# An attention block with a mixture of experts: the expert stage without a barrier, x buffers given back after the split, and another order for the first and last block

## The chip, the cores and the metric

The kernel runs on one core of a Trainium2 chip. The metric is the device time of one execution in microseconds; smaller is better. A profile is taken of one execution, and its times are counted from the first instruction.

## The reference

The input x is 8192 tokens (4 x 2048) of 512 numbers, float32. Two layers follow each other, each with a layer normalisation in front and its input added behind.

```python
x = x + attn(layernorm(x))     # 16 heads of 32
x = x + ffn(layernorm(x))      # 8 experts, the best 2 per token

# attn: the head axis is the sequence axis, so each token attends over its own 16 heads
Q, K, V = (proj(W, b) for ...)                       # n, h, s, d
scores = einsum('nqhd,nkhd->nhqk', Q, K) / sqrt(32)
out = einsum('nhql,nlhd->nqhd', softmax(scores), V)
out.reshape(n, s, e) @ Wo.T + bo                     # rows of heads and tokens are mixed here

# ffn
gate = softmax(x @ Wg); top_val, top_idx = top_k(gate, 2)
top_w = top_val / (sum(top_val) + 1e-9)
out = sum over the two chosen experts e of top_w * (x @ We[e])
```

## The kernel before

**Mixing stage** (`mixing_stage`). The 8192 tokens go through in 16 blocks of 512 (`NB`). Each engine runs its own instruction list, written out by hand: `blocks(engine, iteration)` calls `iteration(b)` for b = 0 to 16, and in it the work of three blocks is interleaved: block p = b + 1 is normalised, transposed and projected to q, k and v (`project`, 12 chunks `o`: 0 to 3 are q, 4 to 7 k, 8 to 11 v), block b attends, and block r = b - 1 is routed. Block 0 is projected ahead of the loop. Semaphores order the engines; every engine executes its list in order, and SyncE (SP) issues the plain DMAs in order.

- Products are exact to float32 by splitting each factor into a rounded upper part and a remainder: three products for one (`PRODUCTS`). ScalarE makes the upper parts, VectorE subtracts for the lower ones.
- q, k and v go from PSUM (`pr`, two banks) by `evacuate` (ScalarE) to `outs`, by SyncE to a scratch in HBM and back in another layout (`store`, `load`). k comes back into `kdi`. How the tokens of a block are ordered along a row of `outs` is the choice of `evacuate`.
- Block b attends in two halves u. `scores` (TensorE) multiplies two tokens at a time, four products side by side in the four column strips `c`, each with token `tok` of q as the stationary and `tok` of k as the moving operand. `maxima`, `shift` and `sums` (VectorE), `exponentials` (ScalarE), `weights` (GpSimd) make the softmax in `wts`; `transpose_weights` turns it, three strips of it are put on `diag` by ScalarE and one by GpSimd (`put`), and `times_v` multiplies with v. `upper_a` and `lower_a` split the result, `project_out` applies Wo, `add` adds x, which gives x1 in `x2`; `store_x1` writes it to `out`.
- Routing of block r: `variances2`, `root2`, `apply2` normalise into `xn2`; `transpose2` and `keep_chunk` turn it, `logits` and `score_experts`, `gate_exponentials` and `choose` choose two experts; `count_chosen` and `find_places` give each chosen pair a row in the list of its expert, and `dispatch` (GpSimd) scatters the rows of `xn2` to `xs_scratch` in eight indirect DMAs. `apply2` waits until the dispatch of the block before has landed. `lg` and `rk`, where logits and counts are made, lie in the banks of the scores.
- Spare tiles: `spare0`, a tile of zeros that lies in the memory of `wts`, is stored by SyncE to the spare rows of `out` and to eight spare tiles of `xs_scratch` behind the loads of block 0. The first `shift`, which is the first to write `wts`, waits for these nine stores (L712). At the end SyncE writes a pad tile behind each expert's list.
- The experts' weights are loaded during the last blocks; `upper_expert` and `lower_expert` split them. When the last block is placed, `make_tables` (VectorE) computes for each of 136 tiles its first row (`tile_row`), its expert (`tile_expert`) and whether it is the first of its expert (`tile_new`). Then four `lower_expert` follow, and the stage's block of code ends with a barrier of all engines.

**Expert stage** (`experts_stage`), a block of code of its own. 8192 x 2 pairs fill between 128 and 135 tiles of 128 rows; `E_TILES` is 136, and the tiles behind the last real one are empty, each counted as new. Per tile: SyncE loads 128 rows of x (`load_x`, L1246, eight buffers `xin`, named s_ex_x in the profile); TensorE transposes them (L1325), three tiles ahead of the products; ScalarE takes the upper part (L1287), VectorE the weight and the lower part (`split`, L1295 to L1301, for tile T + 4 right behind the scaling of tile T); TensorE makes 12 products (L1340); VectorE scales (L1309) into one of four buffers `yout` (s_ex_y); GpSimd scatter-adds the rows to `out` (L1275). Three of its waits:

```python
sp.wait_ge(added[r % U], s * (16 * UE // U) + 16 * (r // U + 1))   # L1250: x buffer is free once its tile's add has landed
dve.wait_ge(added[r % U], s * (16 * UE // U) + 16 * (r // U))      # L1307: yout buffer is free
pool.wait_ge(added[(r - d) % U], s * (16 * UE // U) + 16 * uses + new * 16)   # L1271, d = 1 to 3
```

The last makes the first tile of an expert wait until all adds before it have landed, as they can go to the same rows; in the first step of eight tiles every tile waits so (L1274).

## Time and profile before

| | us |
|---|---|
| runs: median of 3 (lowest, highest) | 1562.7 (1562.63, 1565.04) |
| the profiled execution: its time | 1558.32 |
| its span, first to last instruction | 1556.5 |
| TensorE busy with products | 1420.7 (91%) |
| VectorE, ScalarE, GpSimd busy | 905.1 (58%), 554.7 (36%), 477.0 (31%) |
| DMA | 276.12 MB, mean 177 GB/s |

Busy shares are means over stages with different limits: the projections and the attention of the blocks fill the first 960 us, the routing of the last block and the hand-over some 100, the expert stage the rest. In the profile PE is TensorE, PEld its weight loads, DVE VectorE, ACT ScalarE, POOL GpSimd, SP or SPq SyncE. A row of a timeline merges instructions of one line that follow each other; `[9.28 <-DMA ...]` behind it is the idle time of the engine before it and what ended it, "issue" meaning nothing that the profile shows. Ends of products are modelled.

### The profile page before, as it was taken

How to read it: one execution, taken by the hardware profiler on the slowest of the kernel's cores; microseconds unless marked ns; L12 is line 12 of the kernel's file. 1: busy time of each engine (PE TensorE's matmuls, PEld its weight loads, DVE VectorE, ACT ScalarE, POOL GpSimd, SP SyncE). 2: the span in 40 equal slices, each digit the busy share in tenths (PEclk: the TensorE clock that was granted, in tenths of full speed). 3: DMA queues.
4: the chain of work that ended last, by engine and by line, in shares of the span. 5: the costliest groups of instructions: out<-in, count | busy, mean ns of one | idle time of the engine just before them, and what ended most of it. 6: DMA issues, size and time to landing. Idle time of an engine off the chain costs nothing. (4 is left out here: it accounts for less than half of the span.)

```text
span 1556.5 us, 31110 instructions
## 1 busy us (share of the span) xinstructions
PE 1420.7 (91%) x10496; PEld 1149.2 (74%) x10497; DVE 905.1 (58%) x2059; ACT 554.7 (36%) x838; POOL 477.0 (31%) x335
## 2 busy tenths in 40 slices
PE   6789999999999999999999998518899999999995
PEld 5568888888888888888888887416677877877874
DVE  5257576586586686676676765774344444444442
ACT  3244354354363453453554543521111111111110
POOL 2020322322322322322322322322444444434443
PEclk9989999999999999999999999858999999999998
DMA  6755756757657657666666667735788888879785
GB/s 228 191 148 171 199 165 221 203 163 232 191 164 233 190 169 228 194 177 213 192 187 210 183 178 225 251 141 114 134 146 157 155 152 157 149 137 163 142 161 83
DMA packets 206744, 276.12 MB, mean 177 GB/s; under 512 B 15024, under 2 KB 113712, under 8 KB 204080
## 3 DMA queue, kind: packets, MB, share of 16 engines
q1 hardware_dynamic: 176816, 204.94, 45.9%
q0 software_dynamic: 29824, 69.75, 23.1%
q8 instruction: 70, 1.15, 0.3%
q14 instruction: 34, 0.28, 0.1%
HBM read 133.27 MB, written 141.36 MB: 176 GB/s over the span
## 5 line engine op out<-in xcount | busy, mean ns | idle before, releaser
L1047 PE MATMUL p_pr<-s_xT,s_w_split 128*128 128x512 f32 x2304 | 557.7, 398 | 17.4 <-ACT s_outs L497 14.4
L1047 PEld LDWEIGHTS p_pr<-s_xT,s_w_split 128*128 128x128 f32 x2304 | 429.8, 190 | 115.2 <-ACT s_outs L497 14.8
L1340 PE MATMUL s_fo<-s_w_hi,s_ex_xT 128*128 x1088 | 381.4, 413 | 4.6 <-issue 4.6
L1275 POOL DMA_INDIRECT out<-s_ex_y,s_ex_x x136 | 211.7, 1556 | 297.1 <-issue 178.0
L1340 PEld LDWEIGHTS s_fo<-s_w_hi,s_ex_xT 128*128 128x128 f32 x1088 | 209.9, 193 | 51.7 <-issue 8.5
L1287 ACT CAST s_ex_xT<-s_tp 128x512 fp32r<-128x512 f32 x136 | 79.8, 587 | 417.3 <-PE s_tp L1325 417.3
L634 POOL TENSOR_TENSOR s_wts<-s_wts,s_total 128x1024 f32<-128x1024 f32 x32 | 76.8, 2399 | 467.1 <-DVE s_total L728 467.1
L1340 PE MATMUL s_fo<-s_w_lo,s_ex_xT 128*128 x544 | 217.1, 399 | 0.0
L1309 DVE TENSOR_SCALAR s_ex_y<-s_fo,s_weight 128x512 f32<-128x512 f32 x136 | 102.1, 751 | 183.4 <-PE s_fo L1340 183.4
L657 POOL DMA_INDIRECT xs_scratch<-s_xn,s_slot x128 | 128.0, 1000 | 216.1 <-DVE s_slot L855 173.9
L1094 PE MATMUL p_gp<-s_wo,s_a_split 128*128 128x512 f32 x768 | 179.6, 390 | 4.4 <-DVE s_a_split L751 4.4
L1094 PEld LDWEIGHTS p_gp<-s_wo,s_a_split 128*128 128x128 f32 x768 | 144.1, 188 | 34.8 <-DVE s_a_split L751 4.9
L759 DVE TENSOR_TENSOR s_x<-p_gp,s_x 128x512 f32<-128x512 f32 x64 | 55.7, 871 | 150.3 <-PE p_gp L1094 150.3
L1325 PE MATMUL s_tp<-s_ident,s_ex_x 128*128 128x128 f32 x544 | 84.7, 280 | 47.8 <-DMA s_ex_x<-xs_scratch 47.8
L1325 PEld LDWEIGHTS s_tp<-s_ident,s_ex_x 128*128 128x128 f32 x544 | 68.0, 143 | 69.9 <-DMA s_ex_x<-xs_scratch 36.1
L1340 PEld LDWEIGHTS s_fo<-s_w_lo,s_ex_xT 128*128 128x128 f32 x544 | 105.7, 194 | 18.5
L506 ACT ACTIVATE s_outs<-p_pr,s_bias 128x256 f32<-128x256 f32 x128 | 54.3, 476 | 163.2 <-PE p_pr L1047 163.2
L521 ACT COPY s_diag<-s_wtsT 32x1024 f32<-32x1024 f32 x96 | 102.1, 1063 | 20.4 <-DVE s_wtsT L737 19.3
L1063 PE MATMUL p_sc<-s_kdi,s_q 128*32 128x128 f32 x2048 | 91.6, 324 | 3.2 <-DVE s_wts L716 3.2
L1298 DVE TENSOR_TENSOR s_ex_xT<-s_tp,s_ex_xT 128x512 fp32r<-128x512 f32 x136 | 93.0, 684 | 0.0
L497 ACT ACTIVATE s_outs<-p_pr,s_bias 128x256 f32<-128x256 f32 x128 | 59.8, 527 | 88.4 <-PE p_pr L1047 88.3
L1063 PEld LDWEIGHTS p_sc<-s_kdi,s_q 128*32 128x32 f32 x2048 | 78.4, 182 | 16.9 <-issue 13.4
(121 smaller groups left out, 1348.7 us busy)
## 6 DMA issues: line engine op xcount, KB each, us to landing
s_ex_x<-xs_scratch SPq DMA_DIRECT2D x136, 260.0 KB, 3.3
s_xin<-x SPq DMA_DIRECT2D x16, 1024.0 KB, 5.1
q_scratch<-s_outs SPq DMA_DIRECT2D x64, 256.0 KB, 3.0
s_q<-q_scratch SPq DMA_DIRECT2D x64, 256.0 KB, 4.8
k_scratch<-s_outs SPq DMA_DIRECT2D x64, 256.0 KB, 2.9
s_kdi<-k_scratch SPq DMA_DIRECT2D x64, 256.0 KB
v_scratch<-s_outs SPq DMA_DIRECT2D x64, 256.0 KB, 3.3
s_x<-x SPq DMA_DIRECT2D x64, 256.0 KB
```

Of the source, the lines that this page charges most:

```text
L521: op = nc.scalar.copy(diag[on, :, c, :], wtsT[on])
L634: pool.tensor_tensor(wts[:, :, :, :], wts[:, :, :, :], total[:, :, :].unsqueeze(2).broadcast_to([P, PAIRS, H, NG]), ALU.mult).then_inc(wts ...
L657: pool.indirect_dma_start(xs, bass.IndirectOffsetOnAxis(slot[:, t, k:k + 1], 0), xn2[:, t, :], None).then_inc(listed, 16)
L1047: mm = pe.matmul(pr[:, o % 2, :], w_split[:, sp_, w, c, f:f + P], xT[:, mp, c, :], start=(n == 0), stop=(n == 3 * C - 1))
L1063: mm = pe.matmul(sc[c * W:(c + 1) * W, t * NA:(t + 1) * NA, :], qst[:, :, :].rearrange("p h (g o) -> p o (h g)", g=NG)[:, tok, :], kdi[:, ...
L1094: mm = pe.matmul(gp[:, tau, :], a_split[:, s_, c, 8 * tau:8 * tau + 8, :].rearrange("p h m -> p (h m)"), wo[:, m_, c, :], start=(k == 1), ...
L1275: pool.indirect_dma_start(out, bass.IndirectOffsetOnAxis(xin[:, r, X_ROW:X_ROW + 1].bitcast(U32), 0), yout[:, r % U, :], None, compute_op= ...
L1287: nc.scalar.copy(xT[:, r % U, 0], tp[:, r % U]).then_inc(xT_hi, 1)
L1298: dve.tensor_tensor(xT[:, r % U, 1], tp[:, r % U], xT[:, r % U, 0].bitcast(F32), ALU.subtract).then_inc(xT_lo, 1)
L1309: dve.tensor_scalar(yout[:, r % U, :], fo[:, r % U, :], weight[:, r % U:r % U + 1], None, ALU.mult).then_inc(y_done, 1)
L1325: mm = pe.transpose(tp[:, r % U, c, :], xin[:, r, c * P:(c + 1) * P], ident[:, :])
L1340: mm = pe.matmul(fo[:, r % U, :], xT[:, r % U, s_, c, :], w.rearrange("p e m -> p (e m)"), start=(k == 0), stop=(k == 3 * C - 1))
```

## The change

- The expert stage runs in the same block of code as the mixing stage, without the barrier. Its PSUM tiles lie over those of the mixing stage. Each engine goes on when its own list ends; SyncE waits for tables, pads and scatters, TensorE for the tables and the last uses of PSUM. VectorE subtracts the lower parts of experts 2 and 3 behind the tables, those of 4 and 5 behind the first four splits, GpSimd those of 6 and 7 behind the last dispatch. A product of the first eight tiles waits for its expert's lower part.
- A buffer of x is given back when its tile is split. The destination rows, which lie in x, are copied to `row_of` for that. There are 135 tiles.
- `spare0` lies in the memory of `xn2`, and its stores go out behind the load of k of block 0. `apply2` of block 0 waits for them.
- `root1(1)` stands behind the ninth evacuation of block 0, before behind the fifth.
- In the last block ScalarE, VectorE and TensorE follow orders of their own (`final_iteration`, and a branch in TensorE's `iteration`); one strip of `diag` is put by VectorE there; the gates of the last two blocks use the banks of `pr`. Behind the last block `lower_expert` 0 and 1 take the places of 2 and 3, one of which moves ahead of `score_experts`.
- k's tokens are stored in another order: the four strips' tokens of one step lie 64 bytes apart, before 8.

```diff
-E_TILES = TOK * TOPK // P + NE
+E_TILES = TOK * TOPK // P + NE - 1
...
+        self.ex_tp = ps_lent("ex_tp", [P, EU, C, P])
+        self.sc = ps("sc", [P, PAIRS, W])
+        self.pv = ps("pv", [P, OCT, NC, W])
+        self.ex_fo = ps_lent("ex_fo", [P, EU, BANK])
+        self.pr = ps("pr", [P, 2, BANK])
+        self.gp = ps("gp", [P, 2, BANK])
...
-        self.spare0 = lent("spare0", [P, XW])
...
+        self.spare0 = lent("spare0", [P, XW])
         self.xn2 = sb("xn2", [P, TPB, XW])
...
+    def gate_banks(r):
+        if isinstance(r, int) and r >= NB - 2:
+            return pr[:, 0, 0:P], pr[:, 1, 0:RK]
+        return flat[:, 0:P], flat[:, BANK:BANK + RK]
...
+        def store_spares():
+            sp.wait_ge(spare0_set, 2)
+            sp.dma_start(out[TOK:TOK + P, :], mem.spare0[:, 0:E]).then_inc(spare0_out, 16)
+            for i in range(SPARE_TILES):
+                sp.dma_start(xs[NE * CAP + i * P:NE * CAP + (i + 1) * P, :], mem.spare0[:, :]).then_inc(spare0_out, 16)
...
             load(p, 1)
+            if b == -1:
+                store_spares()
...
         sp.wait_ge(listed, 16 * TPB * TOPK * NB)
+        sp.wait_ge(tb, T_STEPS)
...
-                    to.rearrange("p (o c g) -> p o c g", c=NC, g=NG),
-                    frm.rearrange("p (o g c) -> p o c g", c=NC, g=NG), ACT.Identity, bias=bias[:, o:o + 1])
+                    to.rearrange("p (x c m) -> p x c m", x=NA * NU, c=NC),
+                    frm.rearrange("p (x m c) -> p x c m", x=NA * NU, c=NC), ACT.Identity, bias=bias[:, o:o + 1])
...
+        def final_iteration(b, r):
+            root2(r)
+            exponentials(b, 0)
+            keep_chunk(r, 0)
+            keep_chunk(r, 1)
+            keep_chunk(r, 2)
+            keep_chunk(r, 3)
+            for c in range(NC - 1):
+                put(b, 0, c)
+            exponentials(b, 1)
+            gate_exponentials(r)
+            upper_a(b, 0)
+            put(b, 1, 0)
+            put(b, 1, 1)
+            upper_expert(0)
+            upper_a(b, 1)
+            upper_expert(1)
+            upper_expert(2)
+
...
         def last_iteration(r):
-            upper_expert(2)
             root2(r)
             upper_expert(3)
-            upper_expert(4)
             for c in range(C):
                 keep_chunk(r, c)
             gate_exponentials(r)
-            for e in range(5, NE):
+            for e in range(4, NE):
                 upper_expert(e)
...
             if o == C:
                 act.wait_ge(wo_in, 16)
                 nc.scalar.copy(wo[:, 0], mem.raw_o[:, :, :]).then_inc(wo_hi_done, 1)
+            if o == 2 * C:
                 root1(1)
...
+            if known(b) and b == NB:
+                for e in range(NE - POOLS, NE):
+                    pool.wait_ge(we_hi, e + 1)
+                    pool.tensor_tensor(
+                        mem.w_lo[:, e], mem.w_raw[:, e], mem.w_hi[:, e].bitcast(F32), ALU.subtract).then_inc(we_lo_pool, 1)
...
-            if known(b) and b == 0 and u == 0:
-                dve.wait_ge(spare0_out, 16 * (1 + SPARE_TILES))
-            else:
+            if not (known(b) and b == 0 and u == 0):
...
-            if not (known(r) and r == 0):
+            if known(r) and r == 0:
+                dve.wait_ge(spare0_out, 16 * (1 + SPARE_TILES))
+                dve.memset(xn2[:, :, X_EXPERT + TOPK:XW], 0.0).then_inc(xn2_set, 1)
...
+        def final_iteration(b, r):
+            add(r, 1, 0)
+            add(r, 1, 1)
+            statistics2(r, 2)
+            statistics2(r, 3)
+            variances2(r)
+            maxima(b, 0)
+            shift(b, 0)
+            apply2(r)
+            sums(b, 0)
+            transpose_v(b, 0)
+            transpose_weights(b, 0)
+            maxima(b, 1)
+            shift(b, 1)
+            score_experts(r)
+            sums(b, 1)
+            choose(r)
+            lower_a(b, 0)
+            transpose_weights(b, 1)
+            on = slice((NC - 2) * W, (NC - 1) * W)
+            dve.wait_ge(wtsT_done, NB * NU)
+            dve.tensor_copy(diag[on, :, NC - 2, :], wtsT[on]).then_inc(diag_dve, 1)
+            transpose_v(b, 1)
+            find_places(r)
+            add_bias(b, 0)
+            add_bias(b, 1)
+            lower_a(b, 1)
+            add(b, 0, 0)
+            add(b, 0, 1)
+            statistics2(b, 0)
+            statistics2(b, 1)
 
         def last_iteration(r):
...
             apply2(r)
+            lower_expert(0)
             dve.memset(mem.spare[:, :], 0.0).then_inc(spare_set, 1)
-            lower_expert(2)
             dve.wait_ge(spare_set, 1)
             dve.wait_ge(late_in, 16)
             dve.tensor_copy(mem.spare[:, X_ROW:X_ROW + 1].bitcast(U32), LATE.of(mem.late, "spare_row")).then_inc(spare_set, 1)
+            lower_expert(1)
             score_experts(r)
             choose(r)
-            lower_expert(3)
             find_places(r)
             dve.wait_ge(pl, NB * P_STEPS)
             dve.tensor_copy(mem.pad_row[:, :], base[:, :]).then_inc(pads_ready, 1)
             make_tables()
-            for e in range(4, NE):
+            dve.wait_ge(tb, T_STEPS)
+            for e in range(2, NE - POOLS - 2):
                 lower_expert(e)
 
...
-                    tok = u * (NC * OCT) + t * NC + c
+                    q_token, k_token = u * (NC * OCT) + t * NC + c, u * (NC * OCT) + c * OCT + t
                     mm = pe.matmul(
                         sc[c * W:(c + 1) * W, t * NA:(t + 1) * NA, :],
-                        qst[:, :, :].rearrange("p h (g o) -> p o (h g)", g=NG)[:, tok, :],
-                        kdi[:, :, :, :].rearrange("p a h (o g) -> p o (a h) g", g=NG)[:, tok],
+                        qst[:, :, :].rearrange("p h (g o) -> p o (h g)", g=NG)[:, q_token, :],
+                        kdi[:, :, :, :].rearrange("p a h (o g) -> p o (a h) g", g=NG)[:, k_token],
                         start=True, stop=True)
...
-                if known(b) and b == NB:
-                    pe.wait_ge(shift_done, NB * NU)
+                if known(r) and r >= NB - 2:
+                    pe.wait_ge(out_done, NB * OUTS)
                 else:
...
+            if known(b) and b == NB - 1:
+                scores(b, 0, 0, OCT)
+                scores(b, 1, 0, OCT)
+                for c in range(C):
+                    transpose2(r, c)
+                    if c % 2 == 1:
+                        logits(b, r, c - 1)
+                        logits(b, r, c)
+                times_v(b, 0)
+                count_chosen(r)
+                project_out(b, 0)
+                times_v(b, 1)
+                project_out(b, 1)
+                return
...
+    row_of = sb("row_of", [P, UE])
...
+    def exists(s, r, ahead):
+        return not isinstance(s, int) or s * UE + r + ahead < E_TILES
...
+        def tile(s, r, first):
+            if exists(s, r, UE):
+                sp.wait_ge(both_done, s * (2 * UE) + 2 * r + 2)
+                carry_wait(sp, carried)
+                load_x(s + 1, r)
...
+                out, bass.IndirectOffsetOnAxis(row_of[:, r:r + 1].bitcast(U32), 0), yout[:, r % U, :], None,
+                compute_op=ALU.add).then_inc(added[r % U], 16)
...
+            dve.tensor_copy(row_of[:, r:r + 1], xin[:, r, X_ROW:X_ROW + 1]).then_inc(both_done, 1)
...
+        for r in range(U):
+            split(0, r)
+        for e in range(4, NE - mixed["POOLS"]):
+            lower_weight(e)
+        for e in range(mixed["POOLS"]):
+            dve.wait_ge(mixed["we_lo_pool"], e + 1)
+            dve.sem_inc(mixed["we_lo"], 1)
+        tiles(dve, tile)
...
+            if first:
+                pe.wait_ge(mixed["we_lo"], e + 1)
...
+        pe.wait_ge(mixed["shift_done"], NB * NU)
+        pe.wait_ge(mixed["pl"], NB * mixed["P_STEPS"])
+        pe.wait_ge(mixed["tb"], mixed["T_STEPS"])
+        for r in range(U - 1):
+            transpose(0, r, True)
+        tiles(pe, tile)
```

## Rows read from the trace of the kernel before

**Rows 1.** stretches of the run: us, busy us of each engine (instructions), granted clock, DMA share, GB/s

```profile
98.00:960.00 862.00, 860.70 (x7520) 699.41 (x7513) 574.49 (x1294) 405.29 (x619) 226.43 (x170) 1.00 0.65 194
...
960.00:1060.00 100.00, 40.00 (x443) 30.09 (x442) 70.72 (x159) 36.51 (x37) 23.95 (x20) 0.72 0.60 194
...
1104.00:1531.00 427.00, 405.76 (x1954) 329.41 (x1955) 199.66 (x489) 71.59 (x122) 192.10 (x124) 0.98 0.84 152
```

**Rows 2.** waits from 0 to 100 us: engine, tile, line, releaser: total us, times, longest

```profile
DVE s_wts L716 <- DMA xs_scratch<-s_spare: 17.0, 1, 17.0
```

**Rows 3.** TensorE in the first block: start us, us, instructions, idle time before and its releaser

```profile
17.28 20.93 PE L1047 MATMUL p_pr<-s_xT,s_w_split 128*128 128x512 f32 x84
...
41.30 15.46 PE L1047 MATMUL p_pr<-s_xT,s_w_split 128*128 128x512 f32 x60 [3.08 <-ACT s_outs L499]
...
84.70 5.00 PE L1047 MATMUL p_pr<-s_xT,s_w_split 128*128 128x512 f32 x12 [14.36 <-ACT s_outs L497]
```

**Rows 4.** SyncE's DMA issues behind the first block's loads

```profile
66.03 3.78 SPq L459 DMA_DIRECT2D out<-s_spare  x1
...
69.85 4.71 SPq L461 DMA_DIRECT2D xs_scratch<-s_spare  x8
```

**Rows 5.** TensorE, times_v of one block and scores of the next (u of 1)

```profile
886.76 1.96 PE L1079 MATMUL p_pv<-s_diag,s_v 128*32 128x128 f32 x64
...
918.80 2.62 PE L1063 MATMUL p_sc<-s_kdi,s_q 128*32 128x128 f32 x64
```

**Rows 6.** last block to expert stage, GpSimd, in order of time

```profile
997.70 1.02 POOL L657 DMA_INDIRECT xs_scratch<-s_xn,s_slot  x1 [7.85 <-DVE s_slot L855]
...
1007.11 0.98 POOL L657 DMA_INDIRECT xs_scratch<-s_xn,s_slot  x1 [8.39 <-issue]
```

**Rows 7.** the same stretch, VectorE

```profile
1017.54 1.92 DVE L790 TENSOR_SCALAR s_xn<-s_x,s_ln_mv,s_ln_rstd 128x512 f32<-128x512 f32 x4 [9.28 <-DMA xs_scratch<-s_xn,s_slot]
...
1029.04 2.28 DVE L916 TENSOR_TENSOR s_w_lo<-s_w_raw,s_w_hi 128x2048 fp32r<-128x2048 f32 x1
...
1042.43 8.89 DVE L916 TENSOR_TENSOR s_w_lo<-s_w_raw,s_w_hi 128x2048 fp32r<-128x2048 f32 x4
```

**Rows 8.** the same stretch, SyncE's issues and the first expert product of TensorE

```profile
1033.49 10.33 SPq L468 DMA_DIRECT2D xs_scratch<-s_spare  x8
...
1052.35 123.93 SPq L1246 DMA_DIRECT2D s_ex_x<-xs_scratch  x36
...
1059.72 0.79 PE L1340 MATMUL s_fo<-s_w_hi,s_ex_xT 128*128 x1
```

**Rows 9.** DMA between the last dispatch and the first expert load

```profile
1045.00:1050.00 5.00, 0.00 (x0) 0.00 (x0) 5.00 (x3) 0.00 (x0) 0.00 (x0) 0.50 0.15 57
```

**Rows 10.** GpSimd's scatter-adds of the first step, first and eighth of eight

```profile
1065.32 1.61 POOL L1275 DMA_INDIRECT out<-s_ex_y,s_ex_x  x1 [22.25 <-DVE s_ex_y L1309]
...
1101.50 1.55 POOL L1275 DMA_INDIRECT out<-s_ex_y,s_ex_x  x1 [3.56 <-DMA out<-s_ex_y,s_ex_x]
```

**Rows 11.** the chain of waits at the first change of expert

```profile
1130.56 5.05 DMA out<-s_ex_y,s_ex_x
...
1136.67 4.81 DMA out<-s_ex_y,s_ex_x
```

**Rows 12.** the chain of waits, first and last of 14 tiles without a stall

```profile
1486.33 2.78 PE s_fo L1340 x12
...
1528.12 2.80 PE s_fo L1340 x12
```

**Rows 13.** GpSimd's last scatter-adds: first, second and last of four

```profile
1532.85 1.56 POOL L1275 DMA_INDIRECT out<-s_ex_y,s_ex_x  x1 [1.66 <-issue]
...
1538.56 1.55 POOL L1275 DMA_INDIRECT out<-s_ex_y,s_ex_x  x1 [4.16 <-issue]
...
1550.27 1.55 POOL L1275 DMA_INDIRECT out<-s_ex_y,s_ex_x  x1 [4.03 <-DMA out<-s_ex_y,s_ex_x]
```

**Rows 14.** costliest groups of the page, GpSimd's product of 128 x 1024

```profile
L634 POOL TENSOR_TENSOR s_wts<-s_wts,s_total 128x1024 f32<-128x1024 f32 x32 | 76.8, 2399 | 467.1 <-DVE s_total L728 467.1
```

More of the change, by code:

```diff
@@ L157, in lent, with ps, ps_lent @@
             return tile
+        def ps(name, shape):
+            return kept.enter_context(nc.psum_tensor(f"p_{name}", shape, F32))
+        def ps_lent(name, shape):
+            with nc.psum_tensor(f"p_{name}", shape, F32) as tile:
+                pass
+            return tile
+        self.ex_tp = ps_lent("ex_tp", [P, EU, C, P])
[4 more added lines that the diff above has]
+        self.gp = ps("gp", [P, 2, BANK])
         TABLE = [P, E_TILES]
@@ L224, in __init__, with mixing_stage @@
         self.weight = sb("weight", [P, EU])
-def mixing_stage(nc, block, sem, ps, sb, mem, x, wqkvT, bqkv, woT, bo, wg, we, identity, consts, late, qkv, xs, out):
+def mixing_stage(nc, block, sem, sb, mem, x, wqkvT, bqkv, woT, bo, wg, we, identity, consts, late, qkv, xs, out):
     OUTS = 3 * C
@@ L457, in _ @@
         iteration(-1)
-        sp.wait_ge(spare0_set, 2)
-        sp.dma_start(out[TOK:TOK + P, :], mem.spare0[:, 0:E]).then_inc(spare0_out, 16)
-        for i in range(SPARE_TILES):
-            sp.dma_start(xs[NE * CAP + i * P:NE * CAP + (i + 1) * P, :], mem.spare0[:, :]).then_inc(spare0_out, 16)
         for b in range(NB + 1):
@@ L521, in put @@
             op = nc.scalar.copy(diag[on, :, c, :], wtsT[on])
-            if c == NC - 2:
+            if c == (1 if known(b) and b == NB - 1 and u == 1 else NC - 2):
                 op.then_inc(diag_act, 1)
@@ L920, in iteration @@
             r, p = b - 1, b + 1
-            final = known(b) and b == NB - 1
+            if known(b) and b == NB - 1:
+                final_iteration(b, r)
+                return
             if routes:
@@ L1004, in _ @@
         dve.memset(mem.spare0[:, :], 0.0).then_inc(spare0_set, 1)
[L1005 to L1006 removed]
+        dve.memset(mem.ones[:, :], 1.0).then_inc(consts_set, 1)
         dve.wait_ge(const_in, 16)
@@ new lines, in tiles, with _, load_x @@
+    def tiles(engine, tile):
+        for r in range(UE):
+            tile(0, r, True)
+        with engine.Fori(1, STEPS - 1) as s:
+            for r in range(UE):
+                tile(s, r, False)
+        for r in range(UE):
+            tile(STEPS - 1, r, False)
+        for r in range(E_TILES % UE):
+            tile(STEPS, r, False)
+    @block.sync
+    def _(sp):
+        def load_x(s, r):
+            row = sp.value_load(tile_row[0:1, bass.ds(s * UE + r, 1)], min_val=0, max_val=XS_ROWS - P)
+            sp.dma_start(xin[:, r, :], xs[bass.ds(row, P), :]).then_inc(x_in[r], 16)
+        def tile(s, r, first):
[3 more added lines that the diff above has]
+                load_x(s + 1, r)
+        for r in range(UE):
+            load_x(0, r)
+        tiles(sp, tile)
+        for r in range(U):
+            sp.wait_ge(added[r], 16 * ((E_TILES - r + U - 1) // U))
@@ new lines, in _, with tile @@
+    @block.gpsimd
+    def _(pool):
+        def tile(s, r, first):
+            new = pool.value_load(tile_new[0:1, bass.ds(s * UE + r, 1)], min_val=0, max_val=1)
+            pool.wait_ge(y_done, s * UE + r + 1)
+            carry_wait(pool, carried)
+            for d in range(1, U):
+                uses = (r - d) // U
+                if not first:
+                    pool.wait_ge(added[(r - d) % U], s * (16 * UE // U) + 16 * uses + new * 16)
+                    carry_wait(pool, carried)
+                elif uses >= 0:
+                    pool.wait_ge(added[(r - d) % U], 16 * (uses + 1))
+            pool.indirect_dma_start(
+                out, bass.IndirectOffsetOnAxis(row_of[:, r:r + 1].bitcast(U32), 0), yout[:, r % U, :], None,
+                compute_op=ALU.add).then_inc(added[r % U], 16)
+        pool.wait_ge(mixed["tb"], mixed["T_STEPS"])
+        tiles(pool, tile)
@@ new lines, in _, with transpose, tile @@
+    @block.tensor
+    def _(pe):
+        def transpose(s, r, first):
+            pe.wait_ge(x_in[r], s * 16 + 16)
+            if not (first and r < U):
+                pe.wait_ge(xT_lo, s * UE + r - U + 1)
+            for c in range(C):
+                mm = pe.transpose(tp[:, r % U, c, :], xin[:, r, c * P:(c + 1) * P], ident[:, :])
+            mm.then_inc(tp_ready, 1)
+        def tile(s, r, first):
+            ahead = r + U - 1
+            if exists(s, r, U - 1):
+                transpose(s + ahead // UE, ahead % UE, first and ahead < UE)
+            e = pe.value_load(tile_expert[0:1, bass.ds(s * UE + r, 1)], min_val=0, max_val=NE - 1)
+            pe.wait_ge(xT_lo, s * UE + r + 1)
+            if first:
+                pe.wait_ge(mixed["we_lo"], e + 1)
+            if not (first and r < U):
+                pe.wait_ge(y_done, s * UE + r - U + 1)
+            k = 0
+            for c in range(C):
+                for s_, m_ in PRODUCTS:
+                    w = (w_hi[:, bass.ds(e, 1), c, :], w_lo[:, bass.ds(e, 1), c, :])[m_]
+                    mm = pe.matmul(
+                        fo[:, r % U, :], xT[:, r % U, s_, c, :], w.rearrange("p e m -> p (e m)"),
+                        start=(k == 0), stop=(k == 3 * C - 1))
+                    k += 1
+            mm.then_inc(fo_ready, 1)
+        pe.wait_ge(mixed["shift_done"], NB * NU)
[4 more added lines that the diff above has]
+        tiles(pe, tile)
```

208 lines of the change are left out of this document (71 added, 137 removed).

## The prediction

> **What bounds the kernel now.** I first read the busy time by stretches of the run [rows 1]. From 98 to 960 us TensorE works 860.7 of 862 us at full clock: there a block of tokens ends sooner only if TensorE has less to do. In the last block and the hand-over (960 to 1060) it works 40 of 100 us, and in the expert stage (1104 to 1531) it idles 21 of 427 us and the mean clock is below full. So three places can give time without less work on TensorE: the start, the hand-over and the expert stage. I read each by the row that ends last. At the start VectorE waits 17.0 us for the stores of the zeroed spare tile [rows 2], and TensorE's sequence has gaps of 3.08 and 14.36 us [rows 3]. At the hand-over the timeline of each engine shows who is last [rows 6 to 9]. In the expert stage the chain of waits goes scatter-add, scatter-add, then a load of x, at a change of expert [rows 11]; without a stall 13 tiles take 1528.12 - 1486.33 = 41.79 us, 3.215 each [rows 12].
>
> The sum is made against the profiled execution's own 1558.3 us (span 1556.5 and 1.8 around it). The runs shown have a median of 1562.7, 4.4 above it; the savings are taken from that in the end. Differences under 0.2%, 3 us, could not be told from none.
>
> **1. Start.** The nine stores leave SyncE after v's loads, 66.03 to 74.56 [rows 4], and `shift(0, 0)` waits for them because `spare0` lies in `wts`. Now `spare0` lies in `xn2`, first written in block 1, and the stores go out behind k's loads. With the wait gone the exponentials, and with them ScalarE's next evacuation, come 17.0 us earlier, more than TensorE's 14.36. Its next 12 products also took 5.00 us, where at the start 84 took 20.93, 2.99 for 12: 2.0 more. That is 16.4. Moving `root1(1)` from the fifth to the ninth evacuation takes away the 3.08 gap, and the slow start behind it, 15.46 - 60 x 20.93/84 = 0.5: 3.6. Together 20.0. Against it stands v: SyncE needs 8.5 us to issue the nine stores, and v's own stores now queue behind them. v is wanted by `transpose_v` behind the first sums, so most of that delay should find room there; I charge 1 for it, and all 8 at the lower end. I take 19; ends 12 and 20.
>
> **2. k's tokens.** The evacuation of k is the same work in another order, and stays hidden behind TensorE's 2.8 us per output chunk. What may change are the scores: `times_v` takes 1.96 us for 64 products of 128x32 by 128x128, `scores` 2.62 for 64 of the same shape [rows 5]. Shapes and count are equal; what differs is that scores read q and k in small pieces, and that the four products that run side by side in the four column strips read k from neighbouring addresses (8 bytes apart; now 64). If reading k at one place is what costs, the gain is 0.66 a call, twice a block, in the 15 blocks where TensorE is the limit: 19.8. If it is the pieces, or q, whose layout stays, it is 0. A loss needs that neighbouring reads help now, which nothing shows: the scores are the slower ones. I lean to the row with the undisturbed pattern, but q remains as it is: 14, ends 0 and 20.
>
> **3. Last block and hand-over.** Block 14's dispatch is eight scatters; the second left 8.39 us after the first with no wait that the profile names, while SyncE's loads of expert weights ran [rows 6], and block 15's normalisation waited 9.28 us for the eight to land [rows 7]. In `final_iteration` the routing of block 14 no longer waits for the second subtraction of block 15 (its banks are `pr`'s), and `add_bias` stands behind it; adding up VectorE's instructions in the new order puts `find_places` some 6 us earlier (an estimate), and expert weights 6 and 7 load later, behind the adds. The normalisation's own inputs were ready at 1017.54 - 9.28 = 1008.3. I take 8; ends 2 (the scatters are stuck as before) and 10.8 (9.28 and 1.5 for the earlier own chain).
> `lower_expert(3)` no longer stands between `choose` and `find_places` (2.28 us at 1029.04, of which TensorE's count covered some 0.6): 1.7.
> The barrier: four subtractions from 1042.43 to 1051.32 had to end, then the first load went at 1052.35 [rows 7, 8]. What the loads really need are the pads, scatters and tables; DMA worked 0.15 x 5 us after 1045, so all had landed by about 1046.6 [rows 9]. Gain 1052.35 - 1046.6 = 5.7. VectorE now does two subtractions after the tables (2 x 2.22), inside the load's and the transposes' 7.4 us (1052.35 to 1059.72); free.
>
> **4. Expert stage.** From the first product, 1059.72, to the scatter of the last tile before the serial end, 1532.85 [rows 8, 13], are 473.1 us for 132 tiles' pace: 132 x 3.215 = 424.4, and 5.6 from a product's start to its scatter (1065.32 - 1059.72) [rows 8, 10]. So 43.1 are stalls: in the first step scatters go out (1101.50 - 1065.32)/7 = 5.17 apart [rows 10], 7 x 1.95 = 13.7 slower than the pace, and the other 29 fall on the seven changes of expert, some 4 each. A buffer of x came free when its scatter-add had landed; at a change of expert scatter T waits for T-1 6.1 us later [rows 11] and lands at about 1142.8, then x of tile T+8 loads, and TensorE, whose order is fixed, stands at its transpose. Now x comes free once split, some four tiles before its product is scaled: the load is off the chain. What is late next? `yout`: the scaling of tile T+4 waits for T's landing. It falls due five tiles after that of T-1: 1130.56 + 16.1 less about 2 us from scaling to scatter, 1144.6, against 1142.8; and TensorE has three more tiles (9.6 us) in hand before it needs the next split. So nothing is left of these stalls.
> In the first step scatters still go one after another, 36.2 us for seven. Tile 15 needs the split behind the scaling of tile 11, which needs scatter 7: 5.6 + 36.2 + 5.2 + 1.9 = 48.9 after the first product, and some 3 more, because VectorE does two subtractions (4.4 us) before the first scaling. TensorE is there at 15 x 3.215 + 2 for the slow start = 50.2. So 1.7 stay. GpSimd's two subtractions of 128x2048, by its 2.40 for 128x1024 [rows 14] 4.8 each, run behind the last dispatch and end before the first scaling. If they hold VectorE up, by as much as 9.6, up to 6 us more stay. The Trainium skill, "SBUF — State Buffer", section "SBUF: two separate sides", has such a lock: a VectorE operation with two SBUF inputs and a GpSimd operation that reads SBUF exclude each other. By it the higher end would hold; no row here shows the two subtractions together.
> With 1.4 for small waits: 43.1 - 1.7 - 1.4 = 40; ends 30 and 43. `row_of` adds one copy of a column per tile to VectorE, which is half idle [rows 1].
>
> **5. Last tile.** The empty tiles at the end scatter one after another, 5.7 to 6.1 apart [rows 13]; one fewer is (1550.27 - 1538.56)/2 = 5.9. I take 5.6, as the last interval was the shorter.
>
> **Sum.** 19 + 14 + 8 + 1.7 + 5.7 + 40 + 5.6 = 94.0. 1558.3 - 94.0 = 1464.3 in a profiled execution; 1562.7 - 94 = 1468.7, rounded to 1469.
>
> **The rivals.** *k's order gives nothing*: everything else as above, 1483. For it speaks that q is read in pieces too. The Trainium skill, "SBUF — State Buffer", section "SBUF: two separate sides", says that TensorE's way to SBUF waits for nobody; by that, neighbouring reads can't disturb each other and this rival holds. Rows 5 show that two calls of equal shape differ by 0.66 us; what makes it they don't show. Chance 0.25.
> *The wait moves to `yout`*: the scatters' order, not the loads, holds the stage. Then the 4 us at each of seven changes come back, 28 in all: 1497. For it: only 1.8 us are between due and landing; against it the three tiles in hand. Chance 0.10.
> *The start gives little*: spare stores delay v (and k) by what they take now, 12 of the 19 lost: 1481. Chance 0.05.
> *Slower than before*: the scatter-adds land late, because eight loads and the adds share the DMA engines without pauses. A pace of four buffers is set by scaling, issue and landing, about 7.5 us by four now; to eat all 94 us over 135 tiles a tile must take 3.215 + 0.70 = 3.91, so landing must grow from 5.7 to about 14 us. Against it: DMA is at 0.84 at nearly full pace [rows 1], 2.9 us a tile. 1563 and above; chance 0.04.
> *The forecast*: 0.56; its own range is 1456 (all upper ends) to 1479.
>
> **Numbers.** 1469. From 1456, where every upper end holds, to 1491, where k gives nothing and 8 more are missing; this leaves out most of the moved wait and the slower case, and some of the second rival. Faster by over 0.2% 0.95, within 0.01, slower 0.04.
>
> **What would show it.** Right: no wait of `shift` for a spare store and TensorE gapless from 17 to 100 us; 64 scores in about 2.0 us; the first expert load some 48 us earlier than 1052, 33 of them from the start and k; y scalings 3.2 us apart through the changes of expert; three scatters at the end. Wrong: scores still at 2.6; the eight scatters of block 14 still broken by a gap of 8; VectorE waiting for scatter-adds in front of its scaling for more than 5 us outside the first step; SyncE waiting with v's stores behind the spares.

## The result, and the profile after

The changed kernel takes 1482.3 us (median of four runs, 1477.5 to 1483.3) against 1562.7, a ratio of 0.949 with a 95% interval of 0.945 to 0.952: faster by about 80 us. The forecast was 1469, so 13 are missing. The two profiled executions are read against each other from here on: spans of 1556.5 and 1480.1 us, 76.4 gained where 94 were forecast. There 17.6 are missing, as the profiled execution before was 4.4 faster than the median of its runs.

| stretch, by instructions that both kernels have | before | after | gain | forecast |
|---|---|---|---|---|
| start to the second `times_v` of block 0 | 113.55 | 97.78 | 15.8 | 19 |
| from there to the scores of block 15 (962.00, 938.61) | 848.45 | 840.83 | 7.6 | 14 |
| from there to the first expert load (1052.35, 1022.52) | 90.35 | 83.91 | 6.4 | 15.4 |
| from there to the first product (1059.72, 1031.06) | 7.37 | 8.54 | -1.2 | 0 |
| from there to the end | 496.8 | 449.0 | 47.8 | 45.6 |

The busy time by stretches shows the two ends of this: in the blocks nothing but TensorE still decides, and in the expert stage, where it idled 21 of 427 us [rows 1], it now works without a pause at full clock (columns as there).

```profile
82.00:938.00 856.00, 853.30 (x7486) 693.63 (x7479) 571.57 (x1295) 403.01 (x618) 224.96 (x170) 1.00 0.66 195
938.00:1038.00 100.00, 47.21 (x456) 35.60 (x455) 77.09 (x166) 36.37 (x37) 35.95 (x22) 0.69 0.65 209
1070.00:1450.00 380.00, 380.00 (x1894) 312.89 (x1893) 204.11 (x600) 69.41 (x119) 190.30 (x123) 1.00 0.84 164
```

**Start.** TensorE, then VectorE, then SyncE's issues in the changed kernel (start, us, instructions, idle time before and its releaser). The two gaps of [rows 3] are gone: 144 products run through. A new one of 4.27 us stands before the first products with v, which then run at a granted clock of 0.50, the lower of the two levels (3.64 us, later 1.95 for the same). VectorE waited 9.35 us for v, and on SyncE the nine spare stores stand in front of v's stores.

```profile
16.85 34.45 PE L1135 MATMUL p_pr<-s_xT,s_w_split 128*128 128x512 f32 x144
...
79.53 3.64 PE L1169 MATMUL p_pv<-s_diag,s_v 128*32 128x128 f32 x64 [4.27 <-ACT s_diag L549]
```
```profile
73.87 1.25 DVE L796 STREAM_TRANSPOSE s_v<-s_v 128x1024 f32<-128x1024 f32 x1 [9.35 <-DMA s_v<-v_scratch]
```
```profile
45.80 5.55 SPq L422 DMA_DIRECT2D xs_scratch<-s_spare  x8
51.39 2.47 SPq L388 DMA_DIRECT2D v_scratch<-s_outs  x4
...
60.25 2.62 SPq L398 DMA_DIRECT2D s_v<-v_scratch  x4
```

**Scores.** TensorE in the block that answers to [rows 5]: 64 scores went from 2.62 to 2.39 us, not to the 1.95 of `times_v`. A block's period fell from 59.49 to 58.94 us.

```profile
863.95 1.95 PE L1169 MATMUL p_pv<-s_diag,s_v 128*32 128x128 f32 x64
...
895.68 2.39 PE L1151 MATMUL p_sc<-s_kdi,s_q 128*32 128x128 f32 x64
```

**Hand-over.** GpSimd, VectorE and SyncE, answering to [rows 6 to 8]. Measured from the scores of block 15, block 14's first scatter leaves 5.3 us earlier, but the second again only after a pause (6.39 now, 8.39 before), and the last one, issued at 984.73, has landed only when VectorE starts at 993.91, 9.2 us later. Two more expert loads left SyncE at 979.28, in the middle of the scatters. Before the change the two loads had left ahead of the first scatter, at 996.74 (the first scatter at 997.70). So the second normalisation starts just 0.24 us earlier than before, counted in the same way; in the kernels below with the same hand-over it is 0.0 to 1.6.

```profile
996.74 1.99 SPq L393 DMA_DIRECT2D s_w_raw<-we  x2
```
That is the row of before; the others are of the changed kernel.

```profile
968.97 1.75 POOL L705 DMA_INDIRECT xs_scratch<-s_xn,s_slot  x1 [1.52 <-DVE s_slot L911]
977.11 0.98 POOL L705 DMA_INDIRECT xs_scratch<-s_xn,s_slot  x1 [6.39 <-issue]
...
984.73 0.96 POOL L705 DMA_INDIRECT xs_scratch<-s_xn,s_slot  x1 [0.30 <-issue]
```
```profile
993.91 1.92 DVE L844 TENSOR_SCALAR s_xn<-s_x,s_ln_mv,s_ln_rstd 128x512 f32<-128x512 f32 x4 [7.03 <-DMA xs_scratch<-s_xn,s_slot]
...
1016.97 8.79 DVE L973 TENSOR_TENSOR s_w_lo<-s_w_raw,s_w_hi 128x2048 fp32r<-128x2048 f32 x2
1027.00 3.15 DVE L1393 SCALAR_TENSOR_TENSOR s_both<-s_ex_x,s_tile_ef 128x2 f32<-128x2 f32 x1 [1.24 <-ACT s_ex_xT L1385]
```
```profile
979.28 1.55 SPq L416 DMA_DIRECT2D s_w_raw<-we  x2
...
1022.52 20.71 SPq L1343 DMA_DIRECT2D s_ex_x<-xs_scratch  x14
```
```profile
1017.56 12.57 POOL L719 TENSOR_TENSOR s_w_lo<-s_w_raw,s_w_hi 128x2048 fp32r<-128x2048 f32 x2
```

The last two VectorE rows and GpSimd's belong together. VectorE's two subtractions take 8.79 us beside those of GpSimd; the same instruction took 2.28 alone [rows 7]. The operation on 128x2 values takes 3.15 us, until GpSimd ends at 1030.13; elsewhere it takes 0.22.

**Expert stage.** VectorE's waits from 1100 to 1460 us (engine, tile, line, releaser: total us, times, longest): it waits for products, and for a scatter-add 0.2 us in all. GpSimd's last scatter-adds are three, 5.8 and 5.9 us apart, as [rows 13].

```profile
DVE s_ex_y L1413 <- PE p_ex_fo L1451: 124.8, 109, 4.6
...
DVE s_ex_y L1413 <- DMA out<-s_ex_y,s_row_of: 0.2, 1, 0.2
```
```profile
1462.33 1.56 POOL L1372 DMA_INDIRECT out<-s_ex_y,s_row_of  x1 [1.16 <-issue]
1468.09 1.56 POOL L1372 DMA_INDIRECT out<-s_ex_y,s_row_of  x1 [4.20 <-issue]
1474.03 1.56 POOL L1372 DMA_INDIRECT out<-s_ex_y,s_row_of  x1 [4.38 <-issue]
```

### The profile page after: what moved, and what is told of

Its sections match the earlier page's. It is cut to its first block, busy times and chain, and to the rows that moved or that the text cites. A ratio compares the mean times of both kernels' runs of the same rounds, so it can differ in the third digit from the quotient of the medians.

```text
span 1480.1 us, 31292 instructions
## 1 busy us (share of the span) xinstructions
PE 1393.2 (94%) x10480; PEld 1134.3 (77%) x10481; DVE 913.5 (62%) x2189; ACT 550.8 (37%) x836; POOL 485.2 (33%) x336
## 4 chain that ended last, share of the span: by engine, by line
PE 86%; DMA 4%; issue 3%; DVE 3%; ACT 2%; POOL 1%; SPq 1%; POOLq 0%; DVEq 0%; ACTq 0%
PE p_pr L1135 34%; PE p_ex_fo L1451 25%; PE p_gp L1184 10%; PE p_ex_tp L1434 4%; PE p_pv L1169 4%; PE p_sc L1151 3%; PE p_gp L1197 2%; PE p_gp L1119 2%; PE p_sc L1212 1%; POOL xs_scratch L705 1%; DVE s_xT L753 1%; ACT s_xT L514 1%; DMA s_v<-v_scratch 1%; DMA out<-s_ex_y,s_row_of 1%; DMA xs_scratch<-s_xn,s_slot 1%
## 5 line engine op out<-in xcount | busy, mean ns | idle before, releaser
L1451 PE MATMUL p_ex_fo<-s_w_hi,s_ex_xT 128*128 x1080 | 372.3, 406 | 1.1 <-DVE s_ex_xT L1397 1.1
L1372 POOL DMA_INDIRECT out<-s_ex_y,s_row_of x135 | 210.7, 1560 | 234.8 <-issue 111.4
L1451 PEld LDWEIGHTS p_ex_fo<-s_w_hi,s_ex_xT 128*128 128x128 f32 x1080 | 204.2, 189 | 43.0 <-issue 1.5
L1385 ACT CAST s_ex_xT<-p_ex_tp 128x512 fp32r<-128x512 f32 x135 | 79.3, 587 | 366.7 <-PE p_ex_tp L1434 366.7
L1451 PE MATMUL p_ex_fo<-s_w_lo,s_ex_xT 128*128 x540 | 212.0, 393 | 0.0
L1413 DVE TENSOR_SCALAR s_ex_y<-p_ex_fo,s_weight 128x512 f32<-128x512 f32 x135 | 101.3, 751 | 160.1 <-PE p_ex_fo L1451 139.3
L1451 PEld LDWEIGHTS p_ex_fo<-s_w_lo,s_ex_xT 128*128 128x128 f32 x540 | 102.6, 190 | 17.9
L1434 PE MATMUL p_ex_tp<-s_ident,s_ex_x 128*128 128x128 f32 x540 | 83.1, 278 | 20.1 <-DMA s_ex_x<-xs_scratch 20.0
L1434 PEld LDWEIGHTS p_ex_tp<-s_ident,s_ex_x 128*128 128x128 f32 x540 | 68.4, 143 | 38.5 <-issue 19.9
L1397 DVE TENSOR_TENSOR s_ex_xT<-p_ex_tp,s_ex_xT 128x512 fp32r<-128x512 f32 x135 | 91.9, 680 | 0.0
```

The source lines that it names most:

```text
L1372: pool.indirect_dma_start(out, bass.IndirectOffsetOnAxis(row_of[:, r:r + 1].bitcast(U32), 0), yout[:, r % U, :], None, compute_op=ALU.add) ...
L1385: nc.scalar.copy(xT[:, r % U, 0], tp[:, r % U]).then_inc(xT_hi, 1)
L1397: dve.tensor_tensor(xT[:, r % U, 1], tp[:, r % U], xT[:, r % U, 0].bitcast(F32), ALU.subtract).then_inc(xT_lo, 1)
L1413: dve.tensor_scalar(yout[:, r % U, :], fo[:, r % U, :], weight[:, r % U:r % U + 1], None, ALU.mult).then_inc(y_done, 1)
L1434: mm = pe.transpose(tp[:, r % U, c, :], xin[:, r, c * P:(c + 1) * P], ident[:, :])
L1451: mm = pe.matmul(fo[:, r % U, :], xT[:, r % U, s_, c, :], w.rearrange("p e m -> p (e m)"), start=(k == 0), stop=(k == 3 * C - 1))
```

## The experiments

The theory after this reading: the places were right, and three things ate gain there: q, whose layout stays, holds the scores; the spare stores hold v; the loads of experts 6 and 7 hold the scatters. The rival for each: the time is lost in something that these edits don't touch. Each kernel below is the changed one with the edit shown. Ratios are to the kernel before, on the same chip as the run; the changed kernel's is 0.949 [0.945, 0.952]. Only q spread, x held, q spread with k at 16 bytes, and the three and five edits together lie clear of that interval. What the other runs show is read from stretches of their traces, not from their whole time.

| edit | us | ratio, 95% interval | span |
|---|---|---|---|
| k together | 1492.2 | 0.954 [0.951, 0.956] | 1486.4 |
| q spread | 1466.1 | 0.936 [0.934, 0.939] | 1464.9 |
| spares later | 1479.4 | 0.945 [0.942, 0.947] | 1478.9 |
| experts 6, 7 later | 1478.8 | 0.945 [0.943, 0.947] | 1474.6 |
| VectorE subtracts | 1481.9 | 0.946 [0.944, 0.949] | 1480.5 |
| x held | 1533.1 | 0.979 [0.976, 0.982] | 1530.3 |
| 136 tiles | 1489.4 | 0.951 [0.948, 0.954] | 1488.2 |
| q, spares, 6 and 7 | 1458.8 | 0.931 [0.929, 0.934] | 1456.9 |
| first step by the rule | 1480.3 | 0.946 [0.943, 0.949] | 1478.0 |
| all five | 1455.0 | 0.930 [0.928, 0.933] | 1453.1 |
| q spread, k 8 bytes | 1482.9 | 0.947 [0.944, 0.949] | 1480.1 |
| q spread, k 16 bytes | 1468.3 | 0.938 [0.935, 0.940] | 1466.0 |

**k together.** k's layout and its index as before:
```
-  q_token, k_token = u*(NC*OCT) + t*NC + c, u*(NC*OCT) + c*OCT + t
+  q_token = k_token = u*(NC*OCT) + t*NC + c
```


> The changed kernel with the old order of k's tokens. If the spread of k's tokens is what brought the 64 scores from 2.62 to 2.39 us: 64 scores at 2.6 us again, a block's period up by 0.5 to 0.6 us (58.92 to about 59.5), and the whole 7 to 9 us over the changed kernel, 1489 to 1491. By the prediction's term (14 us) it would be 1494 to 1497. If the scores became shorter for another cause (what runs beside them), 64 scores stay at 2.4 us and the time within 2 us of 1482.

64 scores take 2.62 us again and a block's period is 59.49, to the digit that of before. So k's spread is worth 0.55 us a block and 7.8 over the stretch of blocks, and no more: that stretch takes 848.6 us here, 848.45 before the change, and 840.7 to 841.0 in all seven kernels that keep k and q as changed.

```profile
902.25 2.62 PE L1151 MATMUL p_sc<-s_kdi,s_q 128*32 128x128 f32 x64
```

**q spread.** q's scratch rows in the order (g, c, o) and not (g, o, c):
```
-  to.rearrange("p (a g o c) -> p g a o c", ...)
+  to.rearrange("p (a g c o) -> p g a c o", ...)
-  q_token = u*(NC*OCT) + t*NC + c
+  q_token = c*(NU*OCT) + u*OCT + t
```


> The changed kernel with q's tokens spread too: four consecutive scores load q's columns 64 bytes apart, not 4. If what is left of the excess of the scores over the products with v (2.39 against 1.96 us for 64) is q's loads: 64 scores at 1.95 to 2.1 us, a block's period 0.5 to 0.9 us shorter, the whole 7 to 14 us under the changed kernel, 1468 to 1475. If what is left lies in reading k, or in something that addresses don't change: 64 scores at 2.3 to 2.4 us and the time within 2 us of 1482.

64 scores take 2.03 us, a block's period is 57.83, 1.11 shorter, and the span is 15.2 shorter, a little more than the 14 expected at most. What was left of the excess goes when q is spread.

```profile
881.12 2.03 PE L1151 MATMUL p_sc<-s_kdi,s_q 128*32 128x128 f32 x64
```

**q spread, and k at 8 and at 16 bytes.** Do the two operands' delays add up, and how far apart is enough? q as in the last run; k's index and layout as before the change, or with two tokens' pairs together (`k_token = u*(NC*OCT) + t//2*8 + c*2 + t%2`).

> q's tokens spread and k's as before the change (8 bytes apart). If the delays by q and by k add up: 64 scores at 2.2 to 2.3 us, 8 us over the run with both spread (1466.1), 1473 to 1475. If the slower of the two sets the pace: with q spread k alone makes them 2.3 to 2.6 us, 1478 to 1490; and if k's place mattered only while q was together: 1466 to 1468.

> q's tokens spread and those of k 16 bytes apart for four consecutive scores (64 in the changed kernel, 8 before). If 16 bytes are enough: 64 scores at 2.0 to 2.05 us and 1465 to 1468. If a distance of 64 bytes is wanted: as with k 8 bytes apart, 1473 to 1475.

They don't add up. With k at 8 bytes 64 scores take 2.60 us although q is spread, and the block's period is 58.98: spreading q alone is worth what spreading k alone is, 0.5 a block, and both together 1.66. In the call of 64 the slower of the two operands sets the pace: 2.39 us with q close (4 bytes apart, as before the change), 2.60 with k close (8 bytes), 2.62 with both. In the block's other half, two calls of 32, it doesn't: with q close, k close and both close the first takes 1.30, 1.44 and 1.72 us, the second 1.45, 1.47 and 1.40, and with both spread they take 1.18 and 1.11. Neither rule, the sum or the slower one, fits all three calls. With k at 16 bytes 64 scores take 2.13 and the period is 57.95, all but 0.12 of the gain.

```profile
895.11 2.60 PE L1151 MATMUL p_sc<-s_kdi,s_q 128*32 128x128 f32 x64
```
```profile
882.80 2.13 PE L1151 MATMUL p_sc<-s_kdi,s_q 128*32 128x128 f32 x64
```

The two calls of 32 with q close (the changed kernel), with k close (k at 8 bytes), with both close (before the change) and with both spread (q spread):

```profile
879.70 1.30 PE L1151 MATMUL p_sc<-s_kdi,s_q 128*32 128x128 f32 x32
...
881.96 1.45 PE L1151 MATMUL p_sc<-s_kdi,s_q 128*32 128x128 f32 x32
```
```profile
879.30 1.44 PE L1151 MATMUL p_sc<-s_kdi,s_q 128*32 128x128 f32 x32
...
881.69 1.47 PE L1151 MATMUL p_sc<-s_kdi,s_q 128*32 128x128 f32 x32
```
```profile
902.51 1.72 PE L1063 MATMUL p_sc<-s_kdi,s_q 128*32 128x128 f32 x32
...
905.18 1.40 PE L1063 MATMUL p_sc<-s_kdi,s_q 128*32 128x128 f32 x32
```
```profile
865.87 1.18 PE L1151 MATMUL p_sc<-s_kdi,s_q 128*32 128x128 f32 x32
...
868.00 1.11 PE L1151 MATMUL p_sc<-s_kdi,s_q 128*32 128x128 f32 x32
```

**Spares later.** `store_spares()` moves from behind `load(p, 1)` back to behind `iteration(-1)`.

> The changed kernel with the nine spare stores issued behind v's first load and the second load of x, where they stood before. If the spares held up v at the start: v in SBUF some 5 to 9 us earlier than 73.8 us, no gap of 4.27 us on TensorE before the first products with v, these at 2.0 us for 64, and the whole 4 to 6 us under the changed kernel, 1476 to 1478. If v is held up by its own stores and by x's load instead, or the spares then hold up block 0's loads: within 2 us of 1482.

v's transposition starts at 69.99, 3.9 us earlier, and the first products with v run at full clock (granted 1.00) without a gap. Block 1's scores start 3.2 us earlier (110.25 against 113.48). Not more, because the next thing is late: q's store now stands behind the spares on SyncE (issued at 70.77), an evacuation waits for it, and TensorE pauses 2.25 us (second row below). The span gains only 1.2: the expert stage of this run has two pauses of TensorE in its first step which the changed kernel's profile lacks (below).

```profile
76.32 1.95 PE L1168 MATMUL p_pv<-s_diag,s_v 128*32 128x128 f32 x64
80.52 5.78 PE L1134 MATMUL p_pr<-s_xT,s_w_split 128*128 128x512 f32 x24 [2.25 <-ACT s_outs L526]
```

**Experts 6 and 7 later.**
```
   sp.wait_ge(pv_ready, NB * NU)
+  sp.wait_ge(listed, 16 * TPB * TOPK * (NB - 1))
   for e in range(6, NE):
```


> The changed kernel with the loads of experts 6 and 7 (2 MB) held until block 14's eight scatters have landed. If these loads slowed the scatters' landing: the last scatter lands some 3 us behind its issue and not 8, the last block's second normalisation begins 4 to 6 us earlier (at 988 to 990 us), so does the first expert load (1017 to 1019), and the whole is 3 to 6 us shorter, 1476 to 1479. If the scatters take as long without them, nothing moves at 994 us; and if the two experts' halves then come too late, the first products or the change to expert 6 wait and the time is 1482 to 1486.

The last scatter of block 14 leaves at 983.95, and VectorE starts 3.6 us later, not 9.2. Less the 1.35 us by which this run came to block 15 earlier, the normalisation is 5.0 and the first expert load 4.8 us earlier. The pause behind the first scatter stays (6.62): these loads don't make it. The edit also holds back the two stores of x1 that stand behind the loads on SyncE (983.96 in the changed kernel, 988.53 here), so the share of the loads alone isn't shown.

```profile
987.57 1.91 DVE L845 TENSOR_SCALAR s_xn<-s_x,s_ln_mv,s_ln_rstd 128x512 f32<-128x512 f32 x4 [1.95 <-DMA xs_scratch<-s_xn,s_slot]
```

**x held, and 136 tiles.** SyncE waits again for the scatter-add before it loads the next x (`sp.wait_ge(added[r % U], ...)` for `both_done`); and, in the other run, `E_TILES` as before.

> The changed kernel in which a buffer of rows is given back only when its scatter-add has landed, as before; the rest of the expert stage stays. If the early return of these buffers is what removed the stalls at the changes of expert: gaps of 4 to 7 us in the scalings at each change again, the stage 30 to 40 us longer, 1512 to 1522. If the missing barrier and the other order of work did it: within 5 us of 1482.

> The changed kernel with 136 expert tiles, as before. If the last tiles, which belong to no expert, are paced by their scatter-adds that wait for each other: four scatters at the end, 5.7 to 6 us apart, and 5.5 to 6 us more, 1487.5 to 1488.5. If a tile costs what TensorE takes for it: 2.7 to 3.2 us more.

The early return of x makes the stage's gain: without it the span is 50.2 us longer, more than the 30 to 40 expected, and first product to end takes 498.3 us with 135 tiles (496.8 before, with 136). That is some 8 us of stalls more than before; 6.6 of them lie ahead of tile 15, which starts 68.97 us behind the first product (62.42 before), and their cause wasn't tried. TensorE waits for x again, 21.3 us in 9 waits from 1080 to 1500 us, and the mean clock from 1070 to 1500 us is 0.97 (1.00 from 1070 to 1450 in the changed kernel). The chain of waits at the first change of expert is that of [rows 11]: scatter-add, scatter-add, load of x.

```profile
PE p_ex_tp L1434 <- DMA s_ex_x<-xs_scratch: 21.3, 9, 4.6
```
```profile
1109.40 5.25 DMA out<-s_ex_y,s_row_of
...
1115.71 4.65 DMA out<-s_ex_y,s_row_of
...
1121.76 3.74 DMA s_ex_x<-xs_scratch
```

With 136 tiles the span is 8.1 us longer, above the 6 expected. Of this 0.7 lies ahead of the first product and 1.6 in a pause of the first step; 5.8 are the tile's, 3.2 of them up to the last product and 2.6 behind it. Four scatter-adds end the run, the last of them 5.5 to 5.7 us apart (1470.80, 1476.52, 1482.06).

**VectorE subtracts.** `POOLS = 0`; VectorE lowers experts 4 to 7 one behind every second tile of the first step.

> The changed kernel with no subtraction of an expert's weights on GpSimd: those of experts 6 and 7 go to VectorE, and VectorE's four of experts 4 to 7 stand one each behind the second, fourth, sixth and eighth tile. If the shared port between GpSimd and VectorE delayed the first products: VectorE's two subtractions before the stage at 2.2 us each and not 8.8 for both, the first product 7.2 to 7.6 us behind the first expert load and not 8.5, the first scaled result some 4 us behind the first product and not 6.7; the whole 1 to 4 us under the changed kernel, 1478 to 1481. If the first step is paced by its serial scatter-adds anyway, the whole stays within 1 us; if VectorE's four late subtractions then hold TensorE up, it is 2 to 9 us longer.

VectorE is free of GpSimd: two subtractions take 4.49 us, and the first scaling comes 4.5 us behind the first product, not 6.7. But the first product comes 8.2 us behind the first load (1022.74 to 1030.89), only 0.4 better, and the span is the same. What was won at the first scaling came back as a pause of 2.0 us at tile 15: its products start 51.9 us behind the first, because they wait for the serial scatter-adds of the first step. The changed kernel reaches tile 15 at 51.05 without a pause, since its first tile, at a granted clock of 0.50 (here 0.66), took 5.99 us and not 4.69.

```profile
1017.21 4.49 DVE L973 TENSOR_TENSOR s_w_lo<-s_w_raw,s_w_hi 128x2048 fp32r<-128x2048 f32 x2
```

**First step by the rule.**
```
-  if not first:
+  if not first or uses >= 1:
       pool.wait_ge(added[...], ... + new * 16)
-  elif uses >= 0: pool.wait_ge(added[(r - d) % U], 16 * (uses + 1))
+  elif uses == 0: pool.wait_ge(added[r - d], 16)
```


> The changed kernel in which the scatter-adds of tiles 5 to 7 wait for the earlier ones only at a change of expert, as those of all later steps do; those of tiles 0 to 4 still wait for all before them. If the serial scatter-adds pace the first step: scalings of tiles 6 to 11 some 3.2 us apart and not 5, no gap on TensorE in the first steps; but the changed kernel's TensorE shows no such gap in its profile (others of its kind one of 2.4 us), so the whole gains 0 to 2.5 us, 1479.5 to 1482.5. If the 5 us are the time of a scatter-add under whatever wait: gaps of 5 us stay.

GpSimd's scatter-adds of tiles 5 to 7 now follow each other by 1.86 us, and tile 15 has 3.8 us in hand (split by 1076.30, multiplied from 1080.08; 0.5 us in the changed kernel). By itself this brings little, as expected: of the 2.1 us in the span, 1.6 are the first tile, which took 4.40 us at a granted clock of 0.71.

```profile
1056.49 1.56 POOL L1372 DMA_INDIRECT out<-s_ex_y,s_row_of  x1 [3.55 <-DMA out<-s_ex_y,s_row_of]
1061.50 1.56 POOL L1372 DMA_INDIRECT out<-s_ex_y,s_row_of  x1 [3.45 <-DMA out<-s_ex_y,s_row_of]
1063.36 1.56 POOL L1372 DMA_INDIRECT out<-s_ex_y,s_row_of  x1 [0.30 <-issue]
```

**Three and five edits together.**

> The changed kernel with q's tokens spread, the spare stores later and the loads of experts 6 and 7 later, all three. If their gains lie in different stretches they add up: 15.2 (q), 3.2 at the start and 4.8 at the hand-over by the spans of the runs with one each, 23 us in all, 1457 to 1462. If the hand-over's wait or the first step's serial scatter-adds take a part back: 1462 to 1468.

> q's tokens spread, spare stores later, experts 6 and 7 later, no subtraction on GpSimd, and the first step's scatter-adds by the rule. If the port's delay was taken back by the serial scatter-adds alone, the two remove 2 to 5 us more than the three edits together (1458.8): 1453.5 to 1457. If something else sets the first step: 1458 to 1460.

1458.8 with the three: 23.2 us by the spans, where the single runs gave 15.2, and 3.2 and 4.8 in their stretches. They lie one behind the other and add up; counted from the scores of block 15 the last normalisation starts 4.5 us earlier than with q spread alone. 1455.0 with all five, 3.8 less, and no pause of TensorE in the first step. That is 27 us under the changed kernel, 14 under the forecast, and the fastest of these kernels; the intervals of the last two overlap, the two spans differ by 3.8.

## Why the prediction was right or wrong

The time lies in the range, and at the 1483 of the rival *k's order gives nothing*. That agreement is an accident. k's order gives 8 us, and other steps missed the rest; only undoing the single step tells this.

**1. Start, 19; measured 15.8.** Both gaps went as worked out. The mis-sized term is the 1 us charged for v behind the spare stores: it cost 4.2 (the 1 and the 3.2 that came back without it), in TensorE's new gap of 4.27 us and the lower clock behind it. With the spares later the 19.0 of the forecast are there (15.8 + 3.2), though with TensorE's pause of 2.25 us in them, and the sign named for it, SyncE with v's stores behind the spares, was in the trace.

**2. k's tokens, 14; measured 7.6 in the trace and 7.8 by undoing it.** That neighbouring addresses of products side by side cost time was right; how they do isn't shown. The step that failed is the price from the call's excess: 0.66 us was taken as k's, with q allowed for by a discount, as if it could be shared out. It can't: on that call k alone gives 0.23, q alone 0.02, both 0.59, and in the whole block 0.55, 0.51 and 1.66. The Trainium skill, "SBUF — State Buffer", section "SBUF: two separate sides", says that TensorE never waits on anyone at its ports; the prediction read this as speaking for no effect. The measurement decides: with the same engines beside it, the place of q and k alone moves 64 products between 2.62 and 2.03 us.

**3. Hand-over, 8 + 1.7 + 5.7; measured 0.24 + 1.9 + 4.3.** The second holds. The third is 1.4 short: the first load left 6.0 us behind the last scatter's issue (1016.53 to 1022.52), where 4.5 were allowed (1042.11 to 1046.6). The first failed, below its lower end. I noted that the loads of experts 6 and 7 move later and did not ask what they would then collide with: they moved from just ahead of block 14's scatters into their middle. Held back, with the two stores behind them, they let the first term grow by 5.0, to 5.2. The pause behind the first scatter, one of the wrong signs, stayed, so the rest may lie there.

**4 and 5. Expert stage and last tile, 45.6; measured 47.8.** Right in mechanism and size: from the first product to the last tile's, TensorE took 431.9 us for 134 tiles at 3.215 (430.8), so 41.3 of the earlier 42.4 us of stalls went, and holding x brought them back. Nothing passed to `yout`, which had more room than the prediction gave it: by [rows 11] the scatter has landed at 1141.5 (1136.67 + 4.81), not at 1142.8. What GpSimd's subtractions cost VectorE, left open between 0 and 6, shows in its 8.79 us for 4.56 of work and in the 128x2 operation that ends as GpSimd does. The Trainium skill, "SBUF — State Buffer", section "SBUF: two separate sides", has such a VectorE operation and such a GpSimd operation exclude each other for a whole instruction; the trace agrees. The delay cost 0.4 of the 1.2 us that the first product lost, and nothing behind it, since the first step's serial scatter-adds set a limit of their own: tile 15 was worked out to start 51.9 us behind the first product, and in the runs in which TensorE paused there it started after 51.4 to 53.3. Of the kernels that keep this rule and the early return of x, only the changed one itself lacks the pause (1.7 forecast); its first tile was the slowest.

The misses are 3.2 at the start, 6.4 in the blocks, 9.0 at the hand-over and 1.2 at the first product, less 2.2 in the stage: 17.6, which is 94 - 76.4.

## What to carry to other kernels

When two operands may make an excess, don't share out its price between them: here each alone gave 0.5 us a block and both 1.66, so change both and measure each. When a transfer moves on a queue, list what is in flight where it lands, not only what waits for it. A time that fits a rival doesn't confirm it; undo the one step.

## What the runs showed of the hardware

- Four products of 128x32 by 128x128 side by side in TensorE's column strips depend on how far apart the four read: 64 of them took 2.62 us with q 4 and k 8 bytes apart, 2.39 with k at 64, 2.60 with q at 64, 2.13 with q at 64 and k at 16, 2.03 with both at 64. Two calls of 32 in the same block order the cases otherwise. Why, the traces don't show.
- Block 14's first scatter is followed by a pause of 6.4 us (8.4 before), that of block 12 by 0.30. In block 14 the loads of experts 2 to 5 left ahead of it (955.88 to 961.78), and the DMA engines are full until 969 us; in the pause itself they are busy for 0.51, and VectorE is idle for 4.51 us of it. Whether these loads make the pause wasn't tried and stays open. GpSimd's second scatter of block 12, and the stretches ahead of block 14's second scatter (columns as in [rows 1]):

```profile
866.65 0.97 POOL L705 DMA_INDIRECT xs_scratch<-s_xn,s_slot  x1 [0.30 <-issue]
```
```profile
958.00:969.00 11.00, 6.03 (x54) 4.80 (x47) 10.52 (x37) 4.12 (x4) 3.52 (x3) 0.66 1.04 328
969.00:977.00 8.00, 5.35 (x79) 4.18 (x78) 3.49 (x4) 3.47 (x3) 1.72 (x1) 1.00 0.51 188
```
